# Grouped convolution and routed experts on one core: statistics read from PSUM, and a rearranged order of steps

## The edit

Seven edits. (1) SyncE issues the seven null tiles of `zsb` after the load of unit 15, no longer after that of unit 10. (2) TensorE's warming matmuls ahead of the router's are 11, not 5, and the 4 ahead of `transpose_x(0)` are gone; the 4 after `transpose_z(0)` are 2. (3) `rank(LAST)` stands ahead of `down(0)` in step 2, not after `transpose_z(3)`. (4) VectorE's `stats_t(n)` reads `ps_t` as soon as the rows are there, and ScalarE's `copy_rows(n)` waits until these statistics are taken; `dispatch(n)` waits for the copy. (5) ScalarE does `router_blocks` ahead of `pad_both(0)`, and `weight_heads(0)` after it. (6) VectorE takes the last chunk's statistics ahead of `slots(LAST - 1)`, and `slots(LAST)` and `write_weights(LAST)` ahead of `add_rows(0)` and `z_tails(3)`. (7) In step 4 VectorE does `z_tails(5)` ahead of `add_rows(2)`.

```diff
-            load_set(U1, U1 + 4, zsa, ROW_A, tab2, 2 * TILES)
+            load_set(U1, U2 - 3, zsa, ROW_A, tab2, 2 * TILES)
             for e in range(1, E):
                 sp.dma_start(zsb[bass.ds(ends_at[E + e], P), :], nulls[:]).then_inc(b_padded, 16)
-            load_set(U1 + 4, U2, zsa, ROW_A, tab2, 2 * TILES + 8)
+            load_set(U2 - 3, U2, zsa, ROW_A, tab2, 2 * TILES + 2 * (U2 - 3 - U1))
...
-            keep_warm(ps_y1, 5)
+            keep_warm(ps_y1, 11)
             centre_router()
             centre(0)
             centre(1)
-            keep_warm(ps_y1, 4)
             transpose_x(0)
...
             transpose_z(0)
-            keep_warm(ps_y0, 4)
+            keep_warm(ps_y0, 2)
...
+                if u == 2:
+                    rank(LAST)
                 if u == UNITS - 1:
                     gate_up(u, 1, at[u])
...
-                if u == 2:
-                    rank(LAST)
...
             def copy_rows(n):
-                act.wait_ge(t_rows_ready, n + 1)
+                act.wait_ge(bn2_ready, n + 1)
...
-            weight_heads(0)
+            router_blocks()
             act.wait_ge(pads_zeroed, 2)
             pad_both(0)
-            router_blocks()
+            weight_heads(0)
...
             def stats_t(n):
-                dve.wait_ge(t_copied, n + 1)
+                dve.wait_ge(t_rows_ready, n + 1)
...
-                                              zr[:, i:i + 2, 0:P].rearrange("p t c -> p c t"))
+                                              ps_t[n % 2][:, t * P:(t + 2) * P].rearrange("p (t c) -> p c t", t=2))
...
+            stats_t(CHUNKS - 1)
+            variance_t(LAST)
             slots(LAST - 1)
             z_tails(0)
             write_weights(LAST - 1)
-            stats_t(CHUNKS - 1)
-            variance_t(LAST)
             z_tails(1)
...
             gated(1)
+            slots(LAST)
+            write_weights(LAST)
             for u in range(2, UNITS + 2):
                 if u == TABLE_UNIT + 1:
                     full_row()
-                add_rows(u - 2)
+                if u != TABLE_UNIT:
+                    add_rows(u - 2)
                 if u + 1 < UNITS:
                     z_tails(u + 1)
-                if u == 2:
-                    slots(LAST)
-                    write_weights(LAST)
+                if u == TABLE_UNIT:
+                    add_rows(u - 2)
...
                     pool.wait_ge(w_ready, n + 1)
                     pool.wait_ge(rstd_written, n + 1)
+                    pool.wait_ge(t_copied, n + 1)
```

## The program it belongs to

```python
x = x + relu(conv3x3_grouped(_ln_c(x)) + bias)      # 8 groups, SAME padding
t = x.reshape(B, H*W, 128)
z = _ln_t(t)                                         # second normalisation
logits = z @ router_w.T                              # 8 experts
topk_vals, topk_idx = top_k(logits, 2); w = softmax(topk_vals)
y_e = (silu(z @ w_gate[e]) * (z @ w_up[e])) @ w_down[e]   # hidden size 256
out = t + sum of w_e * y_e over the two experts of the token
```

## The kernel as it stood

| what | us |
|---|---|
| median of 3 runs | 208.78 |
| lowest and highest | 207.47 and 210.5 |
| the profiled execution | 209.74 |
| its span | 208.0 |
| TensorE busy in it | 188.4 (91%) |
| VectorE, ScalarE, GpSimd busy | 120.9, 112.8, 125.8 |

### Profiler output for the unedited kernel

The page is one execution under the profiler, slowest core; times in us unless marked ns, Lnnn a source line. Parts: engine busy times, 40 slices in busy tenths (PEclk is TensorE's granted clock), DMA queues, the critical chain, the costliest instruction groups (busy, mean ns, idle before and its releaser), DMA issues.

```text
span 208.0 us, 4522 instructions
## 1 busy us (share of the span) xinstructions
PE 188.4 (91%) x1184; PEld 162.6 (78%) x1184; DVE 120.9 (58%) x484; ACT 112.8 (54%) x251; POOL 125.8 (60%) x143
## 2 busy tenths in 40 slices
PE   5999999999999999979998999999999999998400
PEld 4677699989988877869877998999898889997300
DVE  5255778657568877875654555655655555654300
ACT  2378476457543136646655666666665666665100
POOL 6504055786577577477657577633577777776710
PEclk9999999999999999999999999999999999999965
DMA  5999900101011155335696345652333654621100
GB/s 175 341 393 387 310 2 2 53 30 53 28 46 38 40 139 127 96 118 158 199 228 182 101 129 155 193 162 82 78 95 94 174 153 132 171 88 48 50 15 0
DMA packets 22407, 26.34 MB, mean 127 GB/s; under 512 B 4192, under 2 KB 16996, under 8 KB 22384
## 3 DMA queue, kind: packets, MB, share of 16 engines
q1 hardware_dynamic: 18032, 17.46, 29.3%
q0 software_dynamic: 4064, 8.60, 12.1%
q10 hardware_dynamic: 288, 0.01, 0.1%
HBM read 15.84 MB, written 11.41 MB: 131 GB/s over the span
## 4 chain that ended last, share of the span: by engine, by line
PE 74%; DMA 6%; POOL 6%; issue 4%; SPq 3%; DVE 2%; POOLq 1%; ACT 0%; ACTq 0%
PE ps_gu L347 20%; PE ps_y L451 12%; PE ps_gu L433 7%; PE ps_gu L428 7%; PE ps_gu L423 7%; PE ps_h L441 6%; PE ps_z L412 3%; DMA zsb<-zt 3%; PE ps_gu L326 3%; POOL out L1046 2%; PE ps_gu L364 2%; POOL zsa L1024 2%; DMA rwt<-router 2%; PE ps_y L377 2%; PE ps_h L377 2%
## 5 line engine op out<-in xcount | busy, mean ns | idle before, releaser
L1033 POOL DMA_INDIRECT zsb<-zt x38 | 37.0, 973 | 21.0 <-issue 9.0
L1046 POOL DMA_INDIRECT out<-zt x38 | 36.9, 972 | 13.9 <-issue 10.4
L599 ACT ACTIVATE sg<-ps_gu,zt 128x256 f32<-128x256 f32 x76 | 36.1, 475 | 16.5 <-PE ps_gu L433 12.6
L347 PE MATMUL ps_gu<-pad,ckw 128*128 128x256 f32 x192 | 44.1, 382 | 0.2 <-ACT rwp L586 0.2
L451 PEld LDWEIGHTS ps_y<-wall,hT 128*128 128x128 f32 x304 | 39.5, 191 | 5.3 <-issue 2.4
L896 DVE TENSOR_TENSOR hh<-ps_gu,sg 128x512 f32<-128x512 f32 x38 | 26.3, 691 | 28.4 <-ACT sg L599 28.4
L451 PE MATMUL ps_y<-wall,hT 128*128 x304 | 40.3, 275 | 1.5 <-ACT hT L606 1.5
L1024 POOL DMA_INDIRECT zsa<-zr x32 | 31.8, 993 | 16.3 <-DVE zr L785 9.6
L347 PEld LDWEIGHTS ps_gu<-pad,ckw 128*128 128x128 f32 x192 | 35.5, 188 | 6.7 <-issue 1.9
L423 PE MATMUL ps_gu<-wall,z_hi 128*128 x76 | 33.5, 441 | 0.0
L904 DVE SCALAR_TENSOR_TENSOR zt<-ps_y,zt 128x128 f32<-128x128 f32 x76 | 23.1, 346 | 16.9 <-PE ps_y L451 16.9
(11 more groups left out here) (150 smaller groups left out, 218.3 us busy)
## 6 DMA issues: line engine op xcount, KB each, us to landing
zt<-zsb SPq DMA_DIRECT2D x38, 131.0 KB, 2.2
zt<-zsa SPq DMA_DIRECT2D x38, 67.0 KB, 2.3
xt<-x_rows SPq DMA_DIRECT2D x8, 256.0 KB, 7.3
ew<-gate_up_w SPq DMA_DIRECT2D x8, 256.0 KB, 6.8
xp<-x_pairs SPq DMA_DIRECT2D x8, 256.0 KB, 8.2
zsb<-nulls SPq DMA_DIRECT2D x8, 131.0 KB, 4.1
wall<-down_w SPq DMA_DIRECT2D x1, 1024.0 KB, 11.8
ckw<-conv_k SPq DMA_DIRECT2D x2, 384.0 KB, 6.4
```

Of the source, the lines that this page charges most:

```text
L347: last = nc.tensor.matmul(dst, ckw[:, h * BANDS + k, :], pad[n % 2][:, h * IMG:(h + 1) * IMG, below:below + PAIRS, dx:dx + WW], start=k == ...
L599: nc.scalar.activation(sg[u % 2][:, s, :], ps_gu[u % 2][:, s * N:s * N + H], ACT.Silu, scale=zt[:, u % RING, s, RSTD:RSTD + 1]).then_inc(s ...
L1033: nc.gpsimd.indirect_dma_start(zsb, bass.IndirectOffsetOnAxis(row[:, SLOT_B:SLOT_B + 1].bitcast(U32), 0), row, None, bounds_check=last_row ...
L1046: nc.gpsimd.indirect_dma_start(out, bass.IndirectOffsetOnAxis(row[:, TOKEN:TOKEN + 1].bitcast(U32), 0), row[:, ACC:ACC + P], None, bounds_ ...
```

## On the chip

Run time went down by 1.2%.

| | before | after |
|---|---|---|
| median, us | 208.89 (207.47 to 210.5, 4 runs) | 206.27 (206.13 to 206.94, 4 runs) |
| profiled execution, us | 209.74 | 206.94 |
| its span, us | 208.0 | 205.2 |

The ratio is 0.9875, 95% interval 0.9833 to 0.9917: 2.6 us less (1.7 to 3.5). The forecast was 206.4 with 204.7 to 208.4; 207.4 for the profiled execution, which took 206.94. Some executions of a kernel take over 1.5% more than its fastest; ratios and intervals leave these out (one each of e1, e7 and e8, three of before), medians don't.

What follows compares the result with a forecast made beforehand. With TensorE full in the steady stretches, time could come only from four places: start, convolution to experts, second table, unit 11. Terms summed to -2.35 us: 207.4 for the profiled execution, median 206.4, range 204.7 to 208.4.

Steps and rivals of the forecast that it cites:

- start: Up to the first convolution: earlier clock rise and no warming ahead of the transposes, convolution at 11.6 not 12.82, -1.2 us.
- statistics from PSUM: Second normalisation's statistics: a PSUM operand may cost 0 to 0.07 us each, counted once at the last chunk, +0.1 us.
- convolution to experts: Way from last convolution rows to first gate_up: later copy and z_heads(0), shorter warming, start unchanged, 0 us.
- last chunk's rows: After gated(1): GpSimd's last dispatch 1.2 us earlier, but z_lo(3) later than TensorE wants it, +0.15 us.
- second table: TensorE's 1.04 us wait ahead of the second table: z_tails(5) begins earlier, -0.5 us.
- unit 11: Unit 11's transposes: its load no longer stands behind seven null tiles, all of TensorE's wait goes, -0.9 us.
- units 15 and 16: Null tiles now behind unit 15's load: unit 16's load still fits by about 2 us, no cost.
- rival 1: Start: the clock does not rise earlier, so the start gives 0.1 instead of 1.2 us, 207.5; chance 0.13.
- Rival 3: Start: a new pause before the transposes keeps the clock low longer, slower, about 209.5; chance 0.07.
- Rival 4: Whole kernel: unbroken warming spares other executions a later clock rise, so more is gained, 204.5; chance 0.07.
- The cover: Mid convolution: normalise_x has 2.3 us to spare behind ScalarE's copy, so the copy's 0.8 us delay costs nothing.
- Rival 2: Unit 16: null tiles collide with its load and a late scatter, 0.6 to 1.2 us come back, 207.3; chance 0.11.

Runs made afterwards that it cites:

- e1: Kernel before with only the new start (11 warming matmuls in one piece, none ahead of transpose_x(0), router_blocks first): 208.08 us, ratio 0.9934.
- e7: Changed kernel with 5 warming matmuls instead of 11 and none elsewhere at the start: 207.24 us, ratio 0.9868.
- e8: Changed kernel with slots(LAST) and write_weights(LAST) again behind z_tails(3): 208.34 us, ratio 0.9889.
- e5: Changed kernel with the second normalisation's statistics read from SBUF again, behind the copy: 207.95 us, ratio 0.9884.
- e11: Changed kernel with one null tile behind each load of units 11 to 17 and a ring of ten buffers: 206.48 us, ratio 0.9881.
- e6: Changed kernel with add_rows(2) again ahead of z_tails(5): 207.36 us, ratio 0.986.
- e12: Changed kernel with null tiles spread behind units 11 to 17, ring of ten, and 5 warming matmuls instead of 11: 206.88 us, ratio 0.988.
- e4: Changed kernel with one null tile behind each load of units 11 to 17 instead of seven in a row: 205.96 us, ratio 0.9841.
- e9: The changed kernel once more, unaltered, on the third chip: 206.5 us, ratio 0.9874 against the kernel before.
- e2: Kernel before with only the null tiles moved behind unit 15's load: 207.49 us, ratio 0.9886.

## Afterwards

### Why the prediction came out right, point by point

The time was right, with the mechanism right in most terms and wrong in one cause; that the sum came as close as it did is luck in part. Read from the profiled executions:

| step | predicted | measured |
|---|---|---|
| start | -1.2 | -1.39 (about -1 had the first chunk landed as in before) |
| statistics from PSUM | +0.1 | 0 (418 against 416 ns) |
| convolution to experts | 0 | -0.05 |
| last chunk's rows | +0.15 | near 0 |
| second table | -0.5 | -0.73 |
| unit 11 | -0.9 | -1.47 |
| units 15 and 16 | 0 | +0.7 |
| units 28 to 30 | not considered | +0.45 |
| small differences in other units | not considered | -0.3 |
| sum | -2.35 | -2.80; by the medians -2.6 |

*Start.* The size holds, the cause doesn't. I wrote that the clock would rise after the same 6.4 us of unbroken work, at 8.1. It rose at about 5.8, 4.1 us after the first matmul. The same eleven matmuls stand in one piece in seven more profiled executions, and there it rose anywhere from 4.6 (e5) to 7.7 (e11): that count was no property of the chip. It didn't matter either. In all eight the first convolution begins 3.31 after `xn`, and e7, whose clock is low until about 10.1, loses 0.15 against that. The step that failed is "the pause of 0.73 us is the one thing that the edit removes": the edit also removes four matmuls from the head of an in-order queue, which was in my own row of the chain. What stands between `xn` at 10.18 and the transposes at 11.23 is the queue.

The six warming matmuls that are added ahead of the router need the early rise: at the lower level they would have put the end of the centring at 11.1, as rival 1 has it, where with five it ends at 5.87 + 3.76 = 9.63. The early clock pays for them and gives 0 to 0.15 above that. Rival 1 did not occur. Rival 3 did not occur: TensorE stood still for 1.28 us ahead of the transposes (2.10 in e6), but after the rise, and the first seven convolution records take 1.75, the upper level. Nor did the pause of 0.16 ahead of e7's transposes put the rise off by another 6.4. Rival 4's 204.5 did not come. Its reason, that unbroken warming spares the long runs, finds no clear support: e1 has that warming, and its runs reach from 207.27 to 211.06; e7 and e12 haven't, and theirs reach up to 209.78 and 207.51.

*Statistics.* The cover held: with the copy 0.8 later, TensorE is still busy 42.00 of 42. Of the price I took the upper end of 0 to 0.07 each; the lower was right. The forecast's row at 424 ns was for another instruction. By the Trainium skill ("VectorE: DVE Perf Modes", the TRN2 errata section) an instruction pays 120 cycles from PSUM against 58 from SBUF, which makes an estimate of some 480 ns. This trace doesn't agree for this instruction; the measured number stands.

*Convolution to experts.* The 0 held. I had said that the move saves nothing at the end of the stage. e5 shows what it does there: together with the new order on VectorE it keeps some 0.5 us from being lost.

*Last chunk's rows.* The dispatch came 1.3 earlier, relative to the stage, as forecast. The price did not come: `z_lo(3)` was ready at 83.1 and TensorE took it at 83.27 without a stop, because successive small VectorE instructions start closer together than their lengths say: `write_weights` ended at 82.26, 1.22 after 81.04, and `add_rows(0)` had begun at 82.17. I had put the durations end to end. "All scatters behind it" coming earlier had a use that I didn't see: unit 7 (e8).

*Second table.* As forecast, 0.4 to 0.5 by e6. In all 0.73 came, and part of it is not the swap's: with only the slots put back late (e8) 0.3 to 0.5 is lost here too. The two overlap, and the prediction counted nothing for the slots.

*Null tiles.* The stop at unit 11 was worth 1.4, since I counted only the wait in brackets and not the 0.42 of "issue" in the same step. A step's length against its neighbours (4.37 against 2.93) shows both. Rival 2 happened in part. Units 15 and 16 lost 0.7 in this execution, and between 0 and 1.26 in the seven that have the tiles there. The two halves differ. Unit 15 holds a stop of 0.45 under "issue" and no wait on a load. Unit 16 shows the mechanism that rival 2 named: GpSimd 1.67 late behind a scatter, and a load that lands just as TensorE needs it. Its load was issued at 118.51, 3.1 us ahead of its transposes and not 5.7, since the null tiles left SyncE only from 113.52 to 117.15. "It fits, by about 2 us" was thus too large by the 2 us. Spreading the tiles (e4, e11, e12) leaves no wait on a load there. Units 28 to 30 lost 0.45 in the change; the chain shows unit 28's load waiting for an output scatter to land, and units 29 and 30 I put down to the same. e9's profile doesn't have it, and none of the three with a ring of ten does.

*The sum.* The gains came 1.3 us larger than forecast (start 0.2, statistics 0.1, transition 0.05, last rows 0.15, table 0.2, unit 11 0.6), small ones added 0.3, and 1.15 was given back at units 15, 16 and 28 to 30: the errors met in the middle. The bounds that I gave with the terms add to -3.25 and -0.45, not to -3.4 and -0.9; the stated range is wide enough for both. What hid behind them is a bound I had not looked for: from the first output scatter to the last GpSimd needs 47.3 us, and it takes 47.92 in before and 48.19 in the change. TensorE's stops in the last stage may be worth 0.6 to 0.9 us at most, as long as the first output scatter starts where it does. An earlier start of the output pass was not tried.

### What to carry to other kernels

A warming matmul is an instruction in an in-order queue: ask first what stands behind it and whether that is ready, and only then what the clock gains. The same question tells whose landing counts: an earlier load of x gave nothing while the queue held the transposes. Read a stop as the length of the whole step against its neighbours, not as the number in brackets, and look at the granted clock behind it: in e1, behind a wait of 2.34, the next unit took 1.65 more than 2.93 at the lower level. Look at a wait in several executions before you price it: units 15 and 16 lost anything from 0 to 1.26. And before a stop in the last stage is priced, compare the stage with the floor of the engine that ends it (here instructions times 1.28 us on GpSimd). Don't add parts measured one by one: here -1.4, -2.4 and -1.0 gave -2.6 together.

### What the runs showed of the hardware

- BATCH_NORM_STATS2 over 128x256 costs the same from PSUM (418 ns in the change, 416 in e9) as from SBUF (416 in before, 417 in e5).
- TensorE's rise from 1.2 to 2.4 GHz, read from the lengths of its records while the granted clock reads 1.00 throughout: at about 11.3 in before (unbroken work since 4.92). With unbroken work since 1.69 it came at about 4.6 (e5), 5.8 (the change), 6.9 (e9), 7.4 (e4), 7.6 (e1) and 7.7 (e11). In e7 it came at about 10.1 (work since 5.03 with one pause of 0.16). The same instructions in the same order thus saw it 2.9 to 6.0 us after they began; one rise was not enough to forecast the next.
- The fall: in e1, after TensorE had stood still for 2.34 us, the granted clock read 0.50 from 110 to 113. Units 11 and 12 took 5.72 and 4.58 us, the wait included, where others take 2.93.
- An indirect DMA takes GpSimd 0.97 us, and 0.30 pass before the next: 38 start within 47.3 us.
- TensorE's weight loads stood still for 0.42 (before), 0.45 (the change) and 0.43 us (e2) while seven null tiles of 131 KB were written, put down to "issue", with every operand there. e12 has one of 0.39 at 122.69, 8 us after its last null tile was issued, so such stops are not bound to these writes. What holds them was not separated.
- SyncE needs about 0.5 us to issue each DMA (seven in 3.48 and 3.63), so a burst delays every load behind it by that, apart from its traffic.
